# A graph layer's scatter in four 32-column strips of TensorE, with a copy and a folding matmul behind it

## The diff under test

The scatter's two operands change places: `oh` of a tile (128 edges by 32 nodes) becomes the stationary matrix, in its own strip of 32 of TensorE's columns, and `msg` (128 by 128) moves. The four tiles of a group write four different strips of 32 PSUM partitions and are no longer summed by TensorE. VectorE copies the 128x128 result to SBUF (`collect`), and one more matmul (`fold_tiles`), with the copy stationary and a stack of four 32x32 unit matrices moving, adds the four strips and turns the result into the 128x32 form of before. On TensorE the fold of group g-3 stands behind the second layer of group g. VectorE now adds in group g-3 in its turn g, one turn later than before, and then copies the scatter of group g-2. The wait of the scatter on `m_acc` stays as it was.

```diff
--- before.py
+++ after.py
@@ -101,11 +101,12 @@
         basep = sb("basep", [WP, NG], f32)
         basei = sb("basei", [1, NG], i32)
         npass = sb("npass", [1, 1], i32)
-        cS = sb("cS", [128, 1 + W + 3 + 128], f32)
+        cS = sb("cS", [128, 1 + W + 3 + 128 + W], f32)
         pidx = cS[0:WP, 0:1]
         iota = cS[:, 1:1 + W]
         pmask = cS[0:3, 1 + W:4 + W]
         centre = cS[:, 4 + W:4 + W + 128]
+        fold = cS[:, 4 + W + 128:4 + W + 128 + W]
         W1 = sb("W1", [128, D], f32)
         W2r = sb("W2r", [D, D], f32)
         W2s = sb("W2s", [D, D], f32)
@@ -364,6 +365,7 @@
                 eng.wait_ge(s_np, 1)
 
         oh = sb("oh", [128, MS, TG, W], f32)
+        part = sb("part", [128, 2, D], f32)
         hs = sb("hs", [128, HS, 2, G], f32)
         t2 = sb("t2", [128, 2, TG, D], f32)
         msg = sb("msg", [128, MS, TG, D], f32)
@@ -380,6 +382,7 @@
             sem(f"m_{n}") for n in ("l1", "si", "w", "q", "ot", "oh")]
         m_t1, m_t2, m_rd, m_al, m_msg, m_sc, m_acc, m_up = [
             sem(f"m_{n}") for n in ("t1", "t2", "rd", "al", "msg", "sc", "acc", "up")]
+        m_part, m_fold = sem("m_part"), sem("m_fold")
         m_kvS = [sem(f"m_kvS{i}") for i in range(2)]
         m_kvA = [sem(f"m_kvA{i}") for i in range(2)]
         last = sem("m_last")
@@ -489,14 +492,17 @@
                           skip_group_check=True).then_inc(m_w, 1)
 
             def scat(g):
-
                 pe.wait_ge(m_msg, g + 1)
                 if g >= 1:
                     pe.wait_ge(m_acc, g)
                 for t in range(TG):
-                    m = pe.matmul(SB[:, 0:W], msg[:, g % MS, t, :], oh[:, g % MS, t, :],
-                                  start=(t == 0), stop=(t == TG - 1))
+                    m = pe.matmul(SB[32 * t:32 * t + W, 0:D], oh[:, g % MS, t, :], msg[:, g % MS, t, :],
+                                  start=True, stop=True)
                 m.then_inc(m_sc, 1)
+
+            def fold_tiles(g):
+                pe.wait_ge(m_part, g + 1)
+                pe.matmul(SB[:, D:D + W], part[:, g % 2, :], fold, start=True, stop=True).then_inc(m_fold, 1)
 
             l1(0)
             for g in range(NE + 3):
@@ -504,6 +510,9 @@
                     scat(g - 3)
                 if g < NE:
                     l2(g)
+                if g >= 3:
+                    fold_tiles(g - 3)
+                if g < NE:
                     gq(g)
                     if g % 2 == 0 and g // 2 + 1 < NP:
                         l1(g // 2 + 1)
@@ -550,12 +559,18 @@
                                   rel[:, g * TG:(g + 1) * TG].rearrange("p (t a) -> p t a", a=1)
                                   .broadcast_to([128, TG, W]), ALU.is_equal).then_inc(m_oh, 1)
 
+            def collect(g):
+                dve.wait_ge(m_sc, g + 1)
+                if g >= 2:
+                    dve.wait_ge(m_fold, g - 1)
+                dve.tensor_copy(part[:, g % 2, :], SB[:, 0:D]).then_inc(m_part, 1)
+
             def accumulate(g):
                 at = window_start(dve, dve_base, g)
-                dve.wait_ge(m_sc, g + 1)
+                dve.wait_ge(m_fold, g + 1)
                 if g >= 1:
                     dve.wait_ge(m_acc, g)
-                dve.tensor_tensor(accT[:, bass.ds(at, W)], accT[:, bass.ds(at, W)], SB[:, 0:W],
+                dve.tensor_tensor(accT[:, bass.ds(at, W)], accT[:, bass.ds(at, W)], SB[:, D:D + W],
                                   ALU.add).then_inc(m_acc, 1)
 
             def next_windows():
@@ -585,7 +600,7 @@
 
             window_T(0)
             window_T(1)
-            for g in range(NE + 2):
+            for g in range(NE + 3):
                 if g < NE:
                     s = g % 2
                     dve.wait_ge(m_kv[g % KS], 16 * sum(gathered(i) for i in range(g % KS, g + 1, KS)))
@@ -609,8 +624,10 @@
                     window(g)
                 if g == NE:
                     next_windows()
-                if g >= 2:
-                    accumulate(g - 2)
+                if g >= 3:
+                    accumulate(g - 3)
+                if 2 <= g < NE + 2:
+                    collect(g - 2)
                 if g < NE:
                     dve.wait_ge(m_rd, g + 1)
                     dve.tensor_tensor(cut_alpha(g).rearrange("p (t h) -> p t h", h=H),
@@ -756,11 +773,12 @@
         a = np.pad(arr(a), ((0, pad), (0, 0)))
         return a.reshape(ng, G, R).transpose(0, 2, 1)
 
-    cst = np.zeros((128, 1 + W + 3 + 128), np.float32)
+    cst = np.zeros((128, 1 + W + 3 + 128 + W), np.float32)
     cst[:, 0] = np.arange(128) // NPART
     cst[:, 1:1 + W] = np.arange(W)
     cst[0:3, 1 + W:4 + W] = np.eye(3)
-    cst[:, 4 + W:] = np.eye(128) - 1.0 / D
+    cst[:, 4 + W:4 + W + 128] = np.eye(128) - 1.0 / D
+    cst[:, 4 + W + 128:] = np.tile(np.eye(W), (128 // W, 1))
     w1 = np.concatenate([arr(L0_gnn_rad_W1), arr(L0_gnn_sph_W1)] * 2, 0)
     dst_pad = np.pad(arr(dst), (0, pad), mode="edge")
     src_tiles = np.pad(arr(src), (0, pad)).reshape(ng, TG, 128)
```

## The computation

```python
w_ij = silu(edge_feats @ rad_W1 + rad_b1) @ rad_W2 + rad_b2
w_ij = w_ij + (silu(chi_scalar @ sph_W1 + sph_b1) @ sph_W2 + sph_b2)
q_i = (node_feats @ Wq).reshape(-1, 8, 16)[receivers]
k_j = (node_feats @ Wk).reshape(-1, 8, 16)[senders]
alpha = (q_i * w_ij * k_j).sum(axis=-1) / sqrt(16)
alpha = alpha * cutoffs[:, None]
v_j = (node_feats @ Wv)[senders].reshape(-1, 8, 16)
out = segment_sum(alpha[..., None] * v_j, receivers, num_segments=n_nodes) / 16
x = layernorm(x + out.reshape(-1, 128))
```

## Baseline

| what | value |
|---|---|
| time, median of 3 runs | 2052.09 us (2052.07 to 2052.45) |
| time of the profiled execution | 2054.2 us |
| its span | 2052.9 us |
| PE busy | 1835.2 us (89%) |
| DVE busy | 1397.9 us (68%) |
| POOL busy | 1501.3 us (73%) |
| ACT busy | 554.9 us (27%) |
| mean granted TensorE clock | 0.905 of full speed |

### One profiled run, no edit

How to read it: one execution, slowest core, us unless ns; L and a number is a source line. 1 busy time by engine, 2 the same in 40 slices (tenths; PEclk the granted TensorE clock), 3 DMA queues, 4 the chain that set the end, 5 groups by cost and what they waited for, 6 DMA issues and landing times. The chain is left out here.

```text
span 2052.9 us, 53167 instructions
## 1 busy us (share of the span) xinstructions
PE 1835.2 (89%) x13595; PEld 1472.9 (72%) x13595; DVE 1397.9 (68%) x3387; ACT 554.9 (27%) x943; POOL 1501.3 (73%) x1585
## 2 busy tenths in 40 slices
PE   6699999899899889899989898998999999898886
PEld 5577777777677677677767676776777777676775
DVE  4588767666666667666667676766766577676765
ACT  4333222222222222222222222222222222222223
POOL 2777777777777777777777777777777777777772
PEclk9799989898899999988889999889887799989998
DMA  9855656555555555555555555555555655555543
GB/s 320 249 169 166 168 168 169 169 167 162 154 167 151 167 167 149 167 156 162 162 153 168 150 168 167 149 168 166 150 167 150 166 164 157 165 161 154 165 118 102
DMA packets 192213, 339.60 MB, mean 165 GB/s; under 512 B 79957, under 2 KB 104517, under 8 KB 191909
## 3 DMA queue, kind: packets, MB, share of 16 engines
q0 software_dynamic: 75648, 206.67, 35.4%
q1 hardware_dynamic: 111688, 126.33, 20.5%
q10 hardware_dynamic: 4572, 3.19, 0.6%
HBM read 321.08 MB, written 14.95 MB: 164 GB/s over the span
## 5 line engine op out<-in xcount | busy, mean ns | idle before, releaser
L451 POOL DMA_INDIRECT kvt<-kvtab,srcS x1576 | 1500.2, 952 | 517.4 <-issue 498.5
L519 ACT ACTIVATE hs<-bank,B 128x512 f32<-128x512 f32 x806 | 509.3, 684 | 1429.2 <-PE bank L463 1096.3
L598 DVE TENSOR_TENSOR t<-bank,kvt 128x512 f32<-128x512 f32 (+1 forms) x403 | 273.5, 679 | 553.4 <-DMA kvt<-kvtab,srcS 382.9
L497 PEld LDWEIGHTS bank<-oh,msg 128*128 128x128 f32 x3224 | 429.0, 207 | 203.2 <-issue 160.1
L486 PE MATMUL bank<-W2r,hs 128*128 128x128 f32 x3224 | 508.8, 306 | 2.7 <-ACT hs L519 2.7
L497 PE MATMUL bank<-oh,msg 128*128 128x32 f32 x3224 | 465.0, 290 | 28.2 <-DVE accT L558 27.8
L486 PE MATMUL bank<-W2s,hs 128*128 128x128 f32 x3224 | 468.0, 293 | 0.0
L486 PEld LDWEIGHTS bank<-W2r,hs 128*128 128x128 f32 x3224 | 439.0, 211 | 5.8 <-ACT hs L519 4.2
L486 PEld LDWEIGHTS bank<-W2s,hs 128*128 128x128 f32 x3224 | 436.0, 210 | 0.0
L476 PE MATMUL bank<-qwt,ot 96*128 96x128 bf16 x1612 | 165.9, 228 | 145.5 <-DVE t L604 136.1
L606 DVE TENSOR_REDUCE bank<-t 128x32 f32<-128x512 f32 x403 | 280.0, 695 | 13.9
(11 more groups left out here) (66 smaller groups left out, 224.4 us busy)
## 6 DMA issues: line engine op xcount, KB each, us to landing
eft<-in_ef SPq DMA_DIRECT2D x101, 512.0 KB
kvS<-kvtab SPq DMA_DIRECT2D x2688, 1.0 KB
dbt<-dst SPq DMA_DIRECT2D x101, 384.0 KB
kvA<-kvtab ACTq DMA_DIRECT2D x1920, 1.0 KB
kvt<-kvtab,srcS POOLq DMA_INDIRECT x1576
qwt<-qtab SPq DMA_DIRECT2D x403, 24.0 KB
kvtab<-kvt SPq DMA_DIRECT2D x24, 256.0 KB, 4.2
qtab<-qx SPq DMA_DIRECT2D x12, 384.0 KB, 4.8
```

Source lines behind the costliest of these rows:

```text
L451: pool.indirect_dma_start(kvt[:, g % KS, t, :], None, kvtab, bass.IndirectOffsetOnAxis(ap=srcS[:, g * TG + t:g * TG + t + 1], axis=0),).th ...
L497: m = pe.matmul(SB[:, 0:W], msg[:, g % MS, t, :], oh[:, g % MS, t, :], start=(t == 0), stop=(t == TG - 1))
L519: act.activation(hs[:, g % HS, j, :], HB[i % 4][:, :], ACT.Silu, bias=B1[:, j:j + 1]).then_inc(m_si, 1)
L598: m = dve.tensor_tensor(t1[:, s, a:b, :], tiles(WB[s][:, :])[:, a:b, :], kv[:, :, 0:D], ALU.mult)
```

## Timing with the edit

Slower: a run takes 24.5% more time than it did.

| kernel | time, us | span, us | mean turn of VectorE, us |
|---|---|---|---|
| before | 2052.22 (2051.11 to 2053.67) | 2052.9 | 4.84 |
| after | 2555.04 (2540.92 to 2566.56) | 2554.0 | 6.07 |

The ratio is 1.2452 (95% interval 1.2423 to 1.248): slower by 503 us, and 15 us above 2540 us, the top of the forecast range (2400 us, 8 in 10 between 2270 and 2540 us). A turn here goes from the start of one group's first multiply to that of the next; its mean is the time from the first of the 403 to the last, over 402: 77.63 to 2021.59 us before, 77.94 to 2519.52 us after. What follows the start of the last first multiply is hardly longer (31.3 and 34.5 us).

The account below looks back on a forecast made before the run. The prediction took a VectorE-TensorE loop through the late add as the bound: 403 loops of 5.55 to 5.83 us plus 73 us give 2310 to 2423 us. It forecast 2400 us, 8 in 10 between 2270 and 2540 us.

Parts of the forecast that it names:

- TensorE's saving buys nothing: Main stage: GpSimd's gathers set the pace, 4.91 us per group, so time saved on TensorE's scatter gains nothing by itself.
- a ring longer than the gathers' pace: VectorE's late add, TensorE's scatter and second layer form a loop longer than 4.91 us; slower was given 0.94.
- The ring's full-clock length: Loop of VectorE to end of add 2.57, gap 0.14, scatter 0.5 (estimate), second layer with bias 2.34: 5.55 us.
- The clock's share: At the main stage's granted clock of 0.91, TensorE's 2.84 us become 3.12 us and the loop 5.83 us.
- a lower clock: TensorE idling more could lower its clock; this, or scatter strips run in a row, would give 2500 us and above.
- The time outside the ring: 73 us outside the gathers' 403 groups, added unchanged to the 403 loops.
- The forecast's own sum with the clock: Upper end of the sum: 403 loops of 5.83 us plus 73 us, 2423 us.
- The case against: TensorE keeps enough lead, gathers stay the pace: 2054 us, one copy and fold more in the tail; within 0.2% given 0.04.

## Review

### Why the direction and the mechanism were right, and the size too small

**The main cause.** The forecast was 2400 us, 8 in 10 between 2270 and 2540 us, and the kernel took 2555 us. It became slower by 503 us because the changed order ties VectorE and TensorE into a ring. TensorE's scatter of group g-2 waits for VectorE's add of group g-3; that add now stands near the end of VectorE's turn g and directly ahead of the copy that needs this scatter; the second layer of group g+1 is queued behind the scatter; and VectorE's next turn begins with a multiply that needs that layer. A turn of this ring is 5.6 us with TensorE at full clock, and 6.07 us in the mean, where a group's gathers on GpSimd need 4.91 us (before the change the gathers of 403 groups started from 38.8 to 2018.3 us). With the add alone moved to behind the first multiply, and every strip, copy and fold kept, the changed kernel took 2051.36 us, 0.9997 of the kernel before (0.9987 to 1.0007). With it moved half-way, behind the second multiply, it took 2169 us in one execution. The extra work cost nothing that could be measured there; the place of the add cost the 503 us.

**That TensorE's saving buys nothing: right.** GpSimd's gathers set the pace before. In the changed kernel with the add behind the first multiply TensorE was busy 1728 us against 1835 us before, and the time was the same as before.

**That a ring longer than the gathers' pace arises: right**, and shown from the other side too: the late add alone, put into the kernel before, made the first multiply wait 2034 us for the end of the second layer and took 3527 us (one execution).

**The ring's full-clock length, forecast at 5.55 us: near.** Measured 5.61 us in the mean of 271 turns. VectorE's part was 2.62 us (forecast 2.57), the gap to the scatter 0.15 us (0.14), the second layer with its bias 2.37 us (2.34). The scatter was 0.36 us where 0.5 us was an estimate. Four full-width matmuls with as many moving columns, one half of the second layer, take 1.00 us to the start of the next (1021.15 to 1022.15 us in the trace of the changed kernel), so the four strips overlap and do not run in a row. The Trainium skill, TensorEngine Tiling (Array Packing), section Key Properties, says that tiles operate independently and can load and multiply in parallel; the trace agrees with 0.36 us against 1.00 us. The forecast left out 0.11 us from the end of the bias matmul to the next first multiply, and these two slips nearly cancel.

**The clock's share: mis-sized; this is the first step that failed.** The forecast spread the stage's mean clock of 0.91 evenly over TensorE's 2.84 us, which added 0.28 us to the ring. It named a lower clock as a way to 2500 us and above, but the stage's mean hardly fell: 0.90 between 160 and 2400 us, and 0.89 over the whole run. The half-clock time fell mostly on the part of TensorE's work that lies in the ring, of 557 us at half clock 432 us between the start of a scatter and the end of the bias matmul behind it: 128 of 399 second layers took 3.82 us instead of 2.37 us. That makes scatter and second layer 3.21 us in the mean against 2.73 us at full clock, 0.48 us more where 0.28 us was forecast. It cost 128 x 1.47 = 188 us of the 503 us; the ring at full clock cost the rest, 402 x (5.61 - 4.84) = about 310 us, and the tail 3 us. The half clock answered to TensorE's stop in the ring: with five idle matmuls put into that stop, every second turn, 27 layers instead of 128 were slow in the profiled execution, and the kernel took 2403 us. Where the second layers lie in no such ring, half clock in them costs no time: with the add behind the first multiply 70 of 399 were long, 3.67 us each in the mean, and the kernel took 2051 us.

**The time outside the ring: the second step that failed.** The forecast took 73 us, all that lies outside the span of the gathers. But the gathers begin at 38.8 us and VectorE's first turn at 77.6 us, since GpSimd runs ahead of it. When the pace passes from GpSimd to the ring, that lead of 39 us is no longer hidden in the paced part. Outside the 402 turns lie 112 us. With it and the measured turn, 112 + 402 x 6.07 = 2552 us, against 2555 us measured. The forecast's own sum with the clock was 2423 us, and its likeliest value of 2400 us was set below even that; its range up to 2540 us left no room for two errors of the same sign. The miss of 131 us against 2423 us adds up: 0.24 us in each of 402 turns (5.83 to 6.07 us, most of it the clock) is 96 us, the time outside is 39 us, and one turn fewer is 6 us less.

**The case against (TensorE keeps its lead, the gathers stay the pace, 2054 us): wrong as the change stands**, and what the kernel does once the add is moved: 2051 us.

In the changed kernel the scatter and the add touch different columns, but of the same PSUM bank. The Trainium skill, PSUM — Partial Sum Buffer, section "PSUM bank collisions raise a hardware error", says that two engines on one bank and quadrant at once are an error whether or not the bytes overlap. By that page the scatter's wait for the add could not just have been dropped; no run here takes it away.

**What stays open** is what exactly puts TensorE to half clock. In the changed kernel 111 of 128 slow layers came behind a stop of over 2 us ahead of the scatter, yet so did 89 layers of 2.4 us or little more; in two other kernels (the add behind the second multiply, and the late add with the stops filled) over a hundred slow layers each came with stops of 1.0 to 1.7 us, and in the kernel before 54 came with no stop over 0.8 us there. Filling the stops helps in both kernels where it was tried (152 and 678 us), so part of the half clock there is a consequence of TensorE's waits, but no rule on the length of the stop ahead of the scatter fits all the runs. Nor is it shown why the late add alone held TensorE at half clock throughout, and the changed kernel, with nearly the same ring, only in a third of its turns.

### What to carry to other kernels

When an operation is cut into two steps with another engine's step between, write down for each wait in which turn its releaser now runs. A wait that was met one turn early and is now met at the end of the same turn costs the run-ahead of the engine behind it, even if every engine has time to spare; putting the releasing instruction directly behind the first multiply of its turn gave back the whole 503 us here. And when the pace passes from one engine to another, count the new pace from where the new engine starts, and price the clock by the rows at either level of just the instructions in the ring, not by the stage's mean.

### What the runs showed of the hardware

- Four 128x32 float32 matmuls with 128 moving columns in four column strips took 0.36 us up to the start of the next matmuls, the same product with a 128x128 stationary matrix and 32 moving columns 0.89 us. The stationary loads fell from 429.0 to 76.3 us in all.
- A ring between TensorE and another engine can hold TensorE at half clock for the whole kernel. With the add made one turn later in the kernel before, and nothing else changed, 400 of 403 second layers ran slow (4.03 us in the mean against 2.35 us), at a mean clock of 0.61; with six and one idle matmuls in turn in the stops, 142 of 399 did, and the mean clock was 0.89 (one execution of each). The idle work made that kernel 678 us shorter.
- In the changed kernel the slow layers are regular: for long stretches exactly every fourth second layer is slow, behind a stop of 2.25 us, while the next such stop, two turns on, is followed by a fast one.
